# Maxima stacked one pair at a time, two groups' scores reordered, and a bias add moved to GpSimd

## The diff under test

There is one batch of maxima for each pair (16 batches where there were 10, most of them of two pairs). In groups 1 and 2 the scores of the first pair run four units ahead of the second pair's. The bias of the first attention's projection is added to x by GpSimd, a quarter after each of the splits 4 to 7, and no longer by VectorE behind the maxima. The model's figure for a split goes from 3000 to 1300 ns, and the places of the early items in TensorE's and GpSimd's queues are put earlier. The loads of stacks follow every second batch.

```diff
@@ -616,6 +616,7 @@
 STEEP = 2
+LEAD, LED = 4, 3
 COPIED_LATE = GROUPS - 2
@@ -684,8 +685,7 @@
 def row_batches():
 
-    ends = [(0, 1), (1, 2)], [(PAIRS - 2, PAIRS - 1), (PAIRS - 1, PAIRS)]
-    return ends[0] + [(p, p + 2) for p in range(2, PAIRS - 2, 2)] + ends[1]
+    return [(p, p + 1) for p in range(PAIRS)]
@@ -696,14 +696,22 @@
         out = [(g, i, j) for pair in ((0, 1), (2, 3)) for i in range(early) for j in pair]
         return out + [(g, i, j) for i in range(early, units) for j in range(GROUP)]
 
-    middle = [(g, i, j) for g in range(1, GROUPS - 1) for i in range(units) for j in range(GROUP)]
-    return by_pair(0) + middle + by_pair(GROUPS - 1)
+    def led(g):
+
+        first, second = ([(g, i, j) for i in range(units) for j in pair] for pair in ((0, 1), (2, 3)))
+        out = first[:PAIR * LEAD]
+        for n in range(0, PAIR * units, PAIR):
+            out += second[n:n + PAIR] + first[n + PAIR * LEAD:n + PAIR * LEAD + PAIR]
+        return out
+
+    middle = [(g, i, j) for g in range(LED, GROUPS - 1) for i in range(units) for j in range(GROUP)]
+    return by_pair(0) + [x for g in range(1, LED) for x in led(g)] + middle + by_pair(GROUPS - 1)
 
-SPLIT_NS, ROWS_NS, PICK_NS = 3000.0, 5700.0, 1000.0
+SPLIT_NS, ROWS_NS, PICK_NS = 1300.0, 5700.0, 1000.0
@@ -745,8 +753,9 @@
-EARLY_PE = ((3200.0, 450.0), (4500.0, 450.0), (8500.0, 900.0), (10500.0, 900.0), (21000.0, 450.0), (22500.0, 450.0))
-EARLY_ROOT = 14000.0
+EARLY_PE = ((2800.0, 450.0), (3300.0, 450.0), (6000.0, 900.0), (7000.0, 900.0), (16000.0, 450.0), (18000.0, 450.0))
+BIAS_FROM = 4
+EARLY_ROOT = 10000.0
@@ -971,6 +980,12 @@
+    def add_bias(self, pool, c):
+        xc = self.core.x[:, CHUNK * c:CHUNK * (c + 1), :]
+        pool.tensor_tensor(xc, xc, self.bo[:, None, :].to_broadcast([P, CHUNK, P]), ALU.add).then_inc(self.biased.sem, 1)
+
+        pool.wait_ge(self.biased.sem, self.biased.at(c + 1))
+
@@ -985,14 +1000,9 @@
     def add(self, dve, banks):
         x = self.core.x
-        if self.bo is not None:
-            for c in range(CHUNKS):
-                xc = x[:, CHUNK * c:CHUNK * (c + 1), :]
-                last = dve.tensor_tensor(xc, xc, self.bo[:, None, :].to_broadcast([P, CHUNK, P]), ALU.add)
-            last.then_inc(self.biased.sem, 1)
         self.copy_sums(dve, banks)
         if self.bo is not None:
-            dve.wait_ge(self.biased.sem, self.biased.at(1))
+            dve.wait_ge(self.biased.sem, self.biased.at(CHUNKS))
@@ -1419,6 +1429,8 @@
                 else:
                     split_batch(item[1])
+                    if early and early.bo is not None and 0 <= item[1] - BIAS_FROM < CHUNKS:
+                        early.add_bias(pool, item[1] - BIAS_FROM)
@@ -1447,8 +1459,8 @@
                 stack_rows(b)
-                if b >= 1:
-                    load(b + 2)
+                if b >= 1 and b % PAIR:
+                    load(b // PAIR + 3)
                 if early and b == GROUPS - 2:
                     early.load(sp)
```

More of the change, by code:

```diff
@@ L934, in __init__ @@
         self.product = core.counted("early_product_ready", HALVES)
-        self.biased = core.counted("early_bias_added", 1)
+        self.biased = core.counted("early_bias_added", CHUNKS)
         self.added = core.counted("early_added", HALVES)
```

## The program it belongs to

```python
x = x + attn_a(layernorm(x), ...)     # first long attention: rotary, softmax(q k) v, then @ Wo.T + bo
x = x + experts(layernorm(x), ...)
...
x = x + attn_b(layernorm(x), ...)     # second long attention: q k + slope * distance, causal
x = x + lora_experts(layernorm(x), ...)

# inside attn_a, and with other masks attn_b
lsim = jnp.where(mask, neg, jnp.einsum('bid,bjd->bij', q_lat, lkv))
attn = jax.nn.softmax(lsim, axis=-1)
out  = jnp.einsum('bij,bjd->bid', attn, lkv)
return out_all @ Wo.T + bo
```

## The kernel as it stood

| what | before |
|---|---|
| median time of three runs | 1102.01 us |
| the profiled execution's own time | 1099.73 us |
| its span | 1098.0 us |
| VectorE busy in 160:180, 180:200 (first attention) | 18.62 and 19.43 us of 20 |
| ScalarE busy in the same stretches | 16.66 and 17.07 us of 20 |
| ScalarE busy in 130:140, 140:150 | 5.30 and 5.17 us of 10 |
| VectorE's last settling of maxima in the first attention | at 270.57 us |
| last division in the first attention | at 324.62 us |

### Its profile

The page is one execution under the profiler, slowest core; times in us unless marked ns, Lnnn a source line. Parts: engine busy times, 40 slices in busy tenths (PEclk is TensorE's granted clock), DMA queues, the critical chain, the costliest instruction groups (busy, mean ns, idle before and its releaser), DMA issues. The chain is left out here.

```text
span 1098.0 us, 18058 instructions
## 1 busy us (share of the span) xinstructions
PE 932.8 (85%) x6684; PEld 474.1 (43%) x6684; DVE 702.1 (64%) x1515; ACT 587.9 (54%) x1117; POOL 168.5 (15%) x358
## 2 busy tenths in 40 slices
PE   4416999999989999889999769975799999996898
PEld 2212333333337776446776354542333333323554
DVE  4969899998525656557465553355889999415332
ACT  1221668778866664224666423333358877882332
POOL 0130212222210022301000100003022222221000
PEclk9655799999999999899999869987599999988899
DMA  4023111110011000000000010016111110001000
GB/s 99 31 86 87 31 32 54 37 60 3 1 42 66 1 2 1 0 1 1 1 1 1 1 34 1 0 32 191 32 46 31 31 32 3 2 1 35 1 19 19
DMA packets 22426, 31.55 MB, mean 29 GB/s; under 512 B 5808, under 2 KB 14384, under 8 KB 22064
## 3 DMA queue, kind: packets, MB, share of 16 engines
q1 hardware_dynamic: 22344, 30.46, 9.6%
HBM read 22.71 MB, written 7.34 MB: 27 GB/s over the span
## 5 line engine op out<-in xcount | busy, mean ns | idle before, releaser
L1350 ACT ACTIVATE probs<-score_ps 128x512 f32<-128x512 f32 (+2 forms) x640 | 310.7, 572 | 80.5 <-PE score_ps L1204 78.2
L1277 DVE TENSOR_REDUCE negmax<-side_ps 128x2 f32<-128x1024 f32 (+3 forms) x256 | 285.7, 1170 | 24.8 <-PE side_ps L1169 23.8
L1204 PE MATMUL score_ps<-q_stack,k_stack 54*128 54x512 bf16 (+3 forms) x768 | 167.5, 346 | 7.5 <-ACT probs L1350 3.2
L1227 PE MATMUL sums_ps<-probs,v_tok 128*9 128x512 f32 (+3 forms) x1536 | 161.4, 502 | 1.2 <-ACT sums L1340 1.1
L1169 PE MATMUL side_ps<-k_stack,q_stack 54*128 54x512 bf16 (+3 forms) x768 | 141.4, 367 | 9.8 <-DVE negmax L1277 8.6
L2377 PEld LDWEIGHTS banks<-w_moe,square 128*128 128x128 f32 x768 | 101.0, 192 | 47.0 <-issue 41.7
L2426 DVE SCALAR_TENSOR_TENSOR x<-banks,share,x 128x128 f32<-128x128 f32 x256 | 71.9, 345 | 76.3 <-PE banks L2377 75.4
L1388 POOL TENSOR_SCALAR_AFFINE_SELECT probs<-probs 128x512 f32<-128x512 f32 (+1 forms) x120 | 78.3, 669 | 273.0 <-ACT probs L1350 265.8
L2377 PE MATMUL banks<-w_moe,square 128*128 128x128 f32 x768 | 102.1, 276 | 0.8 <-DVE x L2426 0.4
L2362 PE MATMUL banks<-xT_first,w_moe 128*128 128x512 f32 x192 | 100.7, 610 | 0.0
L1204 PEld LDWEIGHTS score_ps<-q_stack,k_stack 54*128 54x128 bf16 x768 | 55.0, 96 | 96.9 <-ACT probs L1350 74.2
(11 more groups left out here) (243 smaller groups left out, 1186.6 us busy)
## 6 DMA issues: line engine op xcount, KB each, us to landing
parts_rot<-parts SPq DMA_DIRECT2D x4, 768.0 KB, 3.7
parts_ali<-parts SPq DMA_DIRECT2D x4, 768.0 KB, 5.6
w_pair<-w_pair SPq DMA_DIRECT2D x1, 2561.0 KB, 10.1
w_lora<-w_lora SPq DMA_DIRECT2D x2, 906.0 KB, 4.5
w_moe<-w_moe SPq DMA_DIRECT2D x1, 1540.0 KB, 6.9
q_stack<-parts_rot SPq DMA_DIRECT2D x16, 96.0 KB
k_stack<-parts_rot SPq DMA_DIRECT2D x16, 96.0 KB
q_stack<-parts_ali SPq DMA_DIRECT2D x16, 96.0 KB
```

What stands on the lines that cost most here:

```text
L1204: last = pe.matmul(score_slot(m)[:, at:at + b - a], k_stack[own(s), first + kt * P:first + (kt + 1) * P], q_stack[own(s), first + a:first ...
L1227: last = pe.matmul(sums_ps[j * SLOT:j * SLOT + DH + 1, a - half * CW:b - half * CW], v_tok[:, g * GROUP + j, kt, :], probs[:, (g * N + i) ...
L1277: last = dve.tensor_reduce(negmax[:, :, pair, first:first + step * (len(segments) - 1) + 1:step], bank[:, :, 0:len(segments) * n_keys * P] ...
L1350: act.activation(probs[:, u % PROBS_RING, j, 0:w], score_slot(m)[:, 0:w], ACT.Exp).then_inc(exp_done.sem, 1)
```

## A guess before measuring

ScalarE's work and its holes were taken to set the end of each attention: 1102.0 - 8.2 + 1.4, about 1095, and 1096 us with something for TensorE's new queue order; range 1089 to 1105 us.

## On the chip

Faster: a run takes 0.65% less time than it did.

| | before | after |
|---|---|---|
| median, first pair of measurements | 1101.83 us (4 runs) | 1093.50 us (4 runs) |
| ratio, 95% interval | | 0.9935 [0.9918, 0.9952] |
| median, measured again | 1100.43 us (17 runs) | 1094.15 us (6 runs) |
| ratio, 95% interval | | 0.9952 [0.9933, 0.9970] |
| span of the profiled execution | 1098.0 us | 1090.9 us, again 1088.7 us |

By the ratios on record the kernel is 0.5 to 0.65% faster; the medians alone differ by 8.3 and 6.3 us (ratios of 0.9924 and 0.9943). The two attentions took 7.4 us less in the first trace (1.7 + 5.7), nearly the whole of the 7.1 us by which the span is shorter. What lies between them was 1.9 us shorter and what comes behind 1.9 us longer; neither is code that the change touches.

A forecast was written before the change was run, and what follows sets the result against it.

The forecast's parts named there:

- The price of the hole: Between groups 0 and 1 of each attention, eight exponentials fill ScalarE's wait: 4.1 us each, about 8 us in all.
- The exchanges: Six more batches per attention at 1.2 us: maxima end about 7 us later, costing 0.7 us each, 1.4 in all.
- the strongest rival: In both attentions VectorE paces the steady stretch; 7 us each goes through to the end: about 1108 us; slower 0.21.
- The bias: Bias adds, 3.38 us of VectorE in the tail, where it has slack; moving them was counted as nothing.

## Looking back

### Why the prediction was right

**The main cause.** ScalarE stood still for 8.06 us in the first attention and 9.28 us in the second between the exponentials of groups 0 and 1, because group 1 could start only when the maxima of both its pairs had been stacked. With one batch per pair and the first pair's scores led, eight exponentials of group 1 run before the second pair's, and what is left of the hole is 5.1 us in four pieces in the first attention and 5.9 us in the second. The led order is worth about half of the gain: with the old order of the scores put back alone the hole was back at 8.14 us and the kernel took 1097.31 us, 3.5 us more than two kernels with the led order that were measured together with it (1093.69 and 1093.85 us). The order needs the batches: with the old batches under the new order the hole was back at 8.06 us, the second attention took 239.07 us beside 238.36 before the change, and the kernel took 1106.73 us beside 1100.15, with a loss in the first attention that wasn't explained.

The other half, 2.8 us, stayed with the old order (0.9979 [0.9963, 0.9994]). It comes with the batches of one pair, the model's figure and the new places of the early items together. In the second attention, which has no early items and no bias, the old order took 234.27 us, nearer to the 232.7 of the changed kernel than to the 238.36 before, so the batches and the figure bring something by themselves. The smaller figure for a split alone, in the kernel before, gave 0.9994 [0.9978, 1.0011]. Batches of one pair with the old figure, and the old places of the early items, weren't tried.

TensorE's clock has a share in all these times. Over the 115 runs whose mean granted clock is on record (one straight line, with a level for each kernel), a kernel's time rises by an estimated 0.25 us for each microsecond that TensorE spends at the lower clock, and the kernel before spent more there than the changed kernel (218 us beside 213 where they were measured together again). At the same clock the change is worth an estimated 4.7 us and no longer 6.3 to 8.3, the led order 2.2 and the rest 2.6: still about half and half.

**The price of the hole: right in sum, not in its parts.** The step was 8 x 0.51 = 4.1 us in each attention, 8.2 in all, less 1.4 us for the batches. With the old order of the scores two of the eight exponentials still run ahead of the hole, so by the prediction's terms the led order was worth 6 x 0.51 us in each attention, 6.1 in all, and batches alone 2.0 - 1.4 = 0.6 us. Measured were 3.5 and 2.8 us (2.2 and 2.6 by the estimate at the same clock). The one term was too large and the other too small, and that the sum came out within 3 us is in part luck. Seventy microseconds after the first maximum ScalarE was 5.0 and 4.5 us of work ahead of the kernel before, about what the hole had been priced at; 2.1 and 2.5 us of that were there with the old order too. The prediction let this lead reach the end. By 190 us, about where the maxima end, it was down to 3.6 and 3.2 us; why wasn't found.

From the first reduction of its maxima to the last division the first attention became 1.7 us shorter and the second 5.7, in sum 7.4 against the 6.8 us that the prediction counted. Of the second's 5.7 us about 1.9 are an estimate for TensorE's clock, which dipped in the tail of the kernel before and not in the changed one; without them the change brought about 5.5 us in the two attentions.

**What the first attention gave back.** There ScalarE's lead over the kernel before fell further, from 3.0 to 0.7 us of work between 200 and 210 us after the first maximum, where the two halves of the first batch element's projection, which is done early, stand back to back in TensorE's queue, 2.05 us in one piece, and ScalarE waits 1.21 and 1.70 us for scores. With the halves set apart the lead at 210 us was 2.2 us, but the attention took 239.95 us against 239.6 to 239.7, as new waits came 10 us later. At 230 us the lead was 2.3 us in the changed kernel, near the 1.7 us that the attention gained. What sets the end of that tail stays open.

**The exchanges: right that they are in slack, sized too high.** The step was six more exchanges of rows (VectorE settles a batch's maxima, and copies and waits for its rows) of 1.2 us, 7 us more of maxima in each attention, and 0.7 us of that at the end. The maxima ended 5.3 and 3.9 us later, 0.9 and 0.7 us an exchange; which part of the 1.2 us was missing wasn't measured. With the pairs behind the first three groups stacked by twos again, four exchanges fewer, the maxima ended 3.1 and 2.2 us sooner and the kernel took 1093.69 us beside 1100.15 (0.9942 [0.9927, 0.9956]), the changed kernel's time, with attentions of 239.03 and 233.81 us. So the strongest rival, that VectorE paces the steady stretch and the extra exchanges go through to the end, is out. The Trainium skill's page "Perfetto Trace Analysis", section "Identifying the Most-Contended Engine", has the engine of highest occupancy as the most contended, to be optimized first (for TensorE it goes by other measures). The trace here goes the other way: from 810 to 820 us VectorE had 8.85 us of work and ScalarE 0.99; the change took no work from VectorE there (9.96 us after it) and filled part of ScalarE's hole, and the kernel became faster.

**The bias: right.** It was counted as nothing. With the bias back on VectorE alone the kernel took 1093.85 us beside 1100.15 (0.9954 [0.9933, 0.9976]), again the changed kernel's time; the adds, 2.49 us on VectorE, then fill a wait for TensorE that is 2.62 us long without them.

**What the prediction left out.** It didn't ask what the smaller figure for a split does. With it the first exponential comes 2.2 us sooner in the first attention and 1.0 in the second. By itself, in the kernel before, it took 1099.48 us beside 1100.43 us (0.9994 [0.9978, 1.0011]): the exponentials of group 0 were over sooner and the hole grew to 9.37 us.

### What to carry to other kernels

Look for an engine that paces the end and for its one long wait, then ask which input comes last there and whether a part of the work can go without it: here eight exponentials needed only one pair's maxima. Splitting the batch, with the smaller figure, brought 2.8 us without the reordering, the reordering some 3.5 us more, and the reordering without the split lost 6.6 us. Work that an engine gains early needn't all reach the end: leads of 5.0 and 4.5 us were 3.6 and 3.2 us when 120 us had passed. Starting a stage sooner can be worth nothing while a later wait stays: 2.2 us at the start bought 0.06%, within its interval, as long as the hole behind it was there. Before the difference of two traces is read to the microsecond, compare the granted clock stretch by stretch: the second attention of equal code took from 232.66 to 235.56 us.

### What the runs showed of the hardware

TensorE's granted clock fell to its lower level, 1.2 GHz, in the tail of the second attention while its matmuls filled 4.3 to 5.0 of each 5 us by their records; in the same stretches without a fall they filled 4.4 to 4.7, so the busy time doesn't tell the two apart. Two of four traces of the same code there had three stretches of 5 us at 0.64 to 0.68, which is some 10 us at 1.2 GHz in all, and took 2.7 to 2.9 us longer than the two that had none. The Trainium skill's page "TensorE: Matmul & The Clock Gate", section "Part 1: The HAM clock gate", says that the clock gate passes either the full or the half rate and that the moment of the change isn't tied to the kernel's start and differs between runs. The traces agree with the two levels (0.50 and 1.00 where a stretch lies within one). That the moment differs is seen too: in the first attention the granted clock from 40 to 50 us after the first maximum was 0.97, 1.00 and 0.83 in three traces of the same code there but for the bias, which comes later. Why two of the four tails had the dips and two had none was not found.

GpSimd took 1.27 to 1.28 us for each of the four adds of the bias to 128x512 float32 from SBUF. VectorE took 0.68 us each with the bias put back on it, 2.49 us for the four. In the kernel before it took 3.38 us: the first two adds there, at 1.13 and 1.12 us, overlapped two of GpSimd's selects on `probs` (277.26 to 278.93 us), and the other two took 0.68. So an add takes 0.6 us longer on GpSimd, and the move cost the kernel nothing that its time shows (1093.5 and 1094.15 us with it, 1093.85 without).
